# Four graph layers on eight cores: the attention's masks made by GpSimd in halves of a graph

### Which function is being tuned?

```python
# GRU part: L = 4 layers, for every graph
for i in range(L):
    hw = jnp.einsum('bnc,cd->bnd', h, weight[i])
    m = jnp.einsum('bjn,bjd->bnd', adj, hw)
    h = _gru_cell(m, h, w_ih[i], w_hh[i], b_ih[i], b_hh[i])
...
# attention part
adj = jnp.minimum(1.0, adj + jnp.eye(n, dtype=adj.dtype)[None])
mask = adj > 0
h = jnp.einsum('bnf,fu->bnu', x, W_pre)
logits = e_s[:, :, None] + e_r[:, None, :]
logits = jax.nn.leaky_relu(logits, negative_slope=0.2)
logits = jnp.where(mask, logits, neg_inf)
att = jax.nn.softmax(logits, axis=1)
out = jnp.einsum('bsr,bru->bsu', att, h)
```

### What was edited?

`mask` moves from VectorE's program to GpSimd's. It is made with the same operation, in halves of a graph (128x1024 elements in place of 128x2048), so there are four operations in place of two. They stand behind `split_hT` of steps 2, 3, 4 and 5, which is the low part that the named step reads, and each `unmask` stands behind the second half of its graph. GpSimd waits for the four transposed pieces itself.

```diff
-            def mask(s):
-
-                nc.vector.tensor_scalar(att[s][:], at[s][:], 0.0, MASKED, ALU.is_le, ALU.mult)\
-                    .then_inc(mask_ready, 1)
...
-            step(2, after_hn=[lambda: mask(X), half_masks], after_p=[lambda: centred(1, wpre, wpre_c, weights_centred)], last=[lambda: split_wg(3)])
+            step(2, after_hn=[half_masks], after_p=[lambda: centred(1, wpre, wpre_c, weights_centred)], last=[lambda: split_wg(3)])
...
-            step(4, after_hn=[lambda: mask(Y)], last=[lambda: first_times_wa(X, 1)])
+            step(4, last=[lambda: first_times_wa(X, 1)])
...
+            def mask(s, h):
+
+                ts = slice(h * HT, (h + 1) * HT)
+                if s == X:
+                    pool.wait_ge(piece_dve, HT)
+                pool.wait_ge(piece_act[s], NT if s == Y else HT)
+                nc.gpsimd.tensor_scalar(att[s][:, ts, :], at[s][:, ts, :], 0.0, MASKED, ALU.is_le, ALU.mult)\
+                    .then_inc(mask_ready, 1)
+
             def unmask(s):
 
-                pool.wait_ge(mask_ready, s + 1)
+                pool.wait_ge(mask_ready, HT * (s + 1))
...
             split_hT(2)
+            mask(X, 0)
             split_hT(3)
+            mask(X, 1)
             unmask(X)
             split_hT(4)
+            mask(Y, 0)
             split_hT(5)
+            mask(Y, 1)
             unmask(Y)
```

### Where does the old version spend its time?

The page is one execution under the profiler, slowest core; times in us unless marked ns, Lnnn a source line. Parts: engine busy times, 40 slices in busy tenths (PEclk is TensorE's granted clock), DMA queues, the critical chain, the costliest instruction groups (busy, mean ns, idle before and its releaser), DMA issues.

```text
span 120.1 us, 1825 instructions; the slowest of 8 cores (118.3 to 120.1 us)
## 1 busy us (share of the span) xinstructions
PE 109.7 (91%) x534; PEld 88.7 (74%) x534; DVE 91.0 (76%) x318; ACT 73.1 (61%) x160; POOL 35.3 (29%) x58
## 2 busy tenths in 40 slices
PE   5799999999999999999999999999895899999900
PEld 4589987767886778788878888788673588899800
DVE  0145699799898986977989979889899697367660
ACT  4373957836855575774766846774487499633620
POOL 3042287028104004321043310400521554522440
PEclk9999999999999999999999999999999999999998
DMA  2999986000000000000000000000000000000022
GB/s 88 238 264 274 330 310 88 15 0 3 0 0 0 5 0 0 0 0 0 0 0 3 0 5 0 0 0 0 0 0 0 0 8 3 0 0 0 2 86 90
DMA packets 4042, 5.44 MB, mean 45 GB/s; under 512 B 960, under 2 KB 2368, under 8 KB 4032
## 3 DMA queue, kind: packets, MB, share of 16 engines
q1 hardware_dynamic: 4032, 5.33, 15.6%
HBM read 4.80 MB, written 0.52 MB: 44 GB/s over the span
## 4 chain that ended last, share of the span: by engine, by line
PE 72%; DVE 14%; DMA 3%; POOL 3%; ACT 2%; issue 2%; POOLq 1%; DVEq 0%
PE b_u L383 4%; PE b_u L381 4%; PE b_u L382 4%; DMA a_raw_x<-in_adj 3%; PE b_t L375 3%; PE b_r L310 3%; PE b_xn L310 3%; PE b_u L391 3%; PE b_lin L474 3%; PE b_r L381 3%; PE b_r L383 3%; PE b_lin L310 3%; PE b_agg L310 3%; PE b_r L382 3%; PE b_z L381 2%; PE b_z L382 2%
## 5 line engine op out<-in xcount | busy, mean ns | idle before, releaser
L1384 POOL TENSOR_TENSOR hT_lo_y<-hT_y,hT_hi_y 128x512 fp32r<-128x512 f32 x3 | 3.9, 1291 | 19.3 <-ACT hT_hi_y L641 19.3
L724 ACT ACTIVATE ng<-rg,bih 128x512 f32<-128x512 f32 x8 | 5.8, 724 | 5.0 <-DVE rg L1017 4.9
L713 ACT ACTIVATE rg<-b_r,half_b 128x512 f32<-128x512 f32 x8 | 5.5, 690 | 5.0 <-PE b_r L383 4.9
L719 ACT ACTIVATE zg<-b_z,half_b 128x512 f32<-128x512 f32 x8 | 5.5, 689 | 4.3 <-PE b_z L383 4.3
L474 PE MATMUL b_lin<-ones,ident 128*128 128x256 f32 x16 | 6.7, 568 | 1.4 <-POOL exps L1306 1.4
L1384 POOL TENSOR_TENSOR hT_lo_x<-hT_x,hT_hi_x 128x512 fp32r<-128x512 f32 x3 | 3.9, 1289 | 14.1 <-ACT hT_hi_x L641 14.1
L1344 POOL TENSOR_TENSOR rstd_y<-ve_y,exps 128x2 f32<-128x2 f32 x6 | 4.5, 752 | 11.3 <-DVE ve_y L951 6.3
L698 ACT ACTIVATE uT_hi<-b_u 128x512 fp32r<-128x512 f32 x8 | 4.8, 600 | 4.7 <-PE b_u L383 2.7
L1012 DVE SCALAR_TENSOR_TENSOR rg<-rg,hb 128x512 f32<-128x512 f32 x8 | 5.5, 688 | 1.5 <-ACT rg L713 1.5
L381 PE MATMUL b_u<-a_hi_y,hn_hi_y 128*128 128x512 f32 x16 | 6.6, 410 | 0.0
L383 PE MATMUL b_u<-a_hi_y,hn_lo_y 128*128 128x512 f32 x16 | 6.3, 392 | 0.0
(11 more groups left out here) (367 smaller groups left out, 368.2 us busy)
## 6 DMA issues: line engine op xcount, KB each, us to landing
a_raw_x<-in_adj SPq DMA_DIRECT2D x4, 256.0 KB, 4.5
a_raw_y<-in_adj SPq DMA_DIRECT2D x4, 256.0 KB, 7.4
wiht<-in_wiht SPq DMA_DIRECT2D x1, 576.0 KB, 9.1
whht<-in_whht SPq DMA_DIRECT2D x1, 576.0 KB, 9.8
x_x<-in_x SPq DMA_DIRECT2D x1, 256.0 KB, 6.3
x_y<-in_x SPq DMA_DIRECT2D x1, 256.0 KB, 7.8
w1t<-in_w1t SPq DMA_DIRECT2D x1, 256.0 KB, 7.9
out<-xo_x SPq DMA_DIRECT2D x2, 128.0 KB, 1.7
```

The lines of the kernel that those rows point to most:

```text
L713: nc.scalar.activation(rg[:], b_r[:], ACT.Tanh, bias=half_b[:, layer, 0:1], scale=0.25)\
L719: nc.scalar.activation(zg[:], b_z[:], ACT.Tanh, bias=half_b[:, layer, 1:2], scale=0.25)\
L724: nc.scalar.activation(ng[:], rg[:], ACT.Tanh, bias=bih[:, layer, 2:3], scale=0.5)\
L1384: nc.gpsimd.tensor_tensor(hT_lo[s][:], hT[s][:], hT_hi[s][:].bitcast(F32), ALU.subtract)\
```

### How long did it take before?

| what | value |
|---|---|
| time, median of 3 runs | 121.64 us (120.79 to 122.87) |
| the profiled execution's own time, and its span | 121.84 us, 120.1 us |
| spans of the cores | 118.3 to 120.1 us |
| busy share of the span: PE, DVE, ACT, POOL | 91%, 76%, 61%, 29% |
| chain that ended last: PE, DVE, POOL | 72%, 14%, 3% |
| granted TensorE clock, core 0 | 0.996 |
| ScalarE's tanh of `b_r` in step 2, in step 4 | 47.23 to 47.92 us, 62.76 to 63.45 us |

### Faster or slower?

Change in run time: +1.4%.

The kernel with the change took 123.19 us, the median of 4 runs (122.47 to 123.98), beside 121.72 us for the kernel before (4 runs, 120.79 to 122.87): a ratio of 1.0139, 95% interval 1.009 to 1.0189, above the range of the prediction. Repeated on two other occasions, on two different chips, the same kernel gave 0.9975 (0.9941 to 1.001; 11 runs, median 121.30 us) and 1.0014 (0.9973 to 1.0054; 10 runs, median 121.96 us). The comparisons leave out runs more than 1.5% above the fastest of their kernel; with so few runs this matters: in the first one it dropped the 122.87 of before and none of the four of after.

What follows compares the result with a forecast made beforehand. The prediction took TensorE, busy throughout steps 2 and 4, to set the pace where the change acts. It summed 121.64 - 0.1 (gain) + 0 (added GpSimd work) to about 121.5 us, with a range of 120.6 to 122.6 us.

Steps and rivals of the forecast that it cites:

- TensorE sets the pace in steps 2 and 4, and freeing VectorE gives it nothing: Steps 2 and 4: TensorE, busy for all 8.26 and 7.47 us, gives back none of the sooner gate arithmetic.
- A gain of 0 to 0.4 us, likely under 0.2, counted as 0.1: Steps 2 and 4: gate arithmetic may start 0.15 and 0.29 us sooner; gain 0 to 0.4 us, likely under 0.2.
- A half costs GpSimd 2.1 to 2.6 us: Four added GpSimd operations of 1024 elements: 2.1 to 2.6 us each, fitting its idle time, so the next hT_lo stays.
- Nothing suggests that VectorE is slowed: VectorE beside GpSimd's added operations: no slowing, as its 128x512 operations take 0.69 us with GpSimd busy or idle.
- The two engines hold each other up, TensorE waits, about 125 us: SBUF contention makes hT_lo or gate arithmetic a microsecond late in three or four steps; slower by over 2%: chance 0.06.
- The sum, 121.64 - 0.1 + 0, and the range, 120.6 to 122.6 us: Whole kernel: 121.64 less 0.1 gained, plus 0 for added GpSimd work, about 121.5 us; within 2%: chance 0.90.

Runs made afterwards that it cites:

- two more halves: The kernel with the change plus two more GpSimd mask operations of 128x1024 into a dead tile, behind the low parts of steps 6 and 7: ratio 0.999 (0.9945 to 1.0035).

### Why was the prediction wrong in its range, and in what it said of VectorE?

The changed kernel first measured 1.4% slower (123.19 against 121.72 us). The main cause is scatter between executions and cores in the loading stage at the start, which the slowest of eight cores carries into the result, and not the work that the change moves. For the one of the four runs that has a trace this is shown; for the other three it is argued from the repeats. In the two first traces the GRU steps take the same time on all 16 cores, 54.0 to 54.2 us, while the slowest core after the change began them 1.1 us later (36.3 against 35.2 us): it had waited 1.16 and 1.06 us for tiles of the adjacency and then ran its next matmuls at half clock. That pair of executions is 0.85 us apart. The kernel before, run again, has a core with the same delay (a wait of 2.11 us, then half clock, a span of 121.3 us beside 117.3 on another core). Timed again, the changed kernel stood at 0.9975 (0.9941 to 1.001) and 1.0014 (0.9973 to 1.0054) of the kernel before.

Point by point:

- **TensorE sets the pace in steps 2 and 4, and freeing VectorE gives it nothing.** Right. TensorE was busy for all 8.26 and 7.47 us before and after.
- **A gain of 0 to 0.4 us, likely under 0.2, counted as 0.1.** Line 1012 did start 0.16 us sooner in step 2 and 0.31 in step 4, but the GRU steps were not shorter: nothing of the 0.1 us is seen.
- **A half costs GpSimd 2.1 to 2.6 us.** Too small: 3.65 us. The estimate took the rate of other operations, 1.10 to 1.29 us for 512 elements; a comparison followed by a multiplication goes at 3.6 ns an element, where VectorE needs 0.6. There was room all the same: GpSimd idled at least 1.29 us ahead of each low part that follows, and the one low part that moved (0.17 us later in step 2) was waiting for VectorE's result. The Trainium skill, "GPSIMD Engine Reference", section "Engine selection", calls one-input work on GpSimd roughly line-rate, in its row on an elementwise addition, multiplication or maximum; for the comparison and multiplication here that does not hold, as 3.65 us is six times VectorE's time for the same elements.
- **Nothing suggests that VectorE is slowed.** This step failed. The reason given was that VectorE's 128x512 operations take 0.69 us with GpSimd busy or idle. They did, but the trace before had no case of the sort that is held up: beside GpSimd's low parts and diagonals, each 128x512 operation that VectorE starts reads a matmul's bank (`uT_lo` from 61.00 us, 0.69 us long, beside the low part from 60.98). After the change, operations with all operands in SBUF start soon behind the halves and the diagonals. Three of the four halves had one starting 0.25 to 0.50 us behind them, and it took 0.40 to 0.66 us longer. On core 0 six operations were longer, by 0.66 (a pair of `a_lo_x`), 0.61, 0.18, 0.43, 0.40 and 0.31 us: 2.6 us, a little more than the 2.44 us that left it, and its busy time stayed at 91 us (91.0 before, 91.3 after). With VectorE's two operations kept beside GpSimd's, the kernel took 1.0073 (1.0037 to 1.0108) of the time before, 1.0 us more in the GRU steps. So the hold-ups are free only because the two masks left VectorE at the same time: they fill the slack which that made. What the removal would be worth without them was not run.
- **The two engines hold each other up, TensorE waits, about 125 us.** This was named as the strongest way to a slower time. Its first half came true and its second did not: the hold-ups are there, but no gate operation came late enough for TensorE to wait.
- **The sum, 121.64 - 0.1 + 0, and the range, 120.6 to 122.6 us.** This step failed too, and it is the one that the measured time missed. The sum puts the loading stage and the slowest of eight cores at nothing, and the range leaves about 1 us on either side, which is no more than the three known runs of the kernel before already spread (120.79 to 122.87 us). In the traced pair the loading stage alone was worth 1.1 us. Single runs of the kernel before spread from 120.77 to 124.59 us over two later occasions, 48 runs. Sets of it differed in their medians too: 122.25 of 23 runs, 121.85 of 25. The two later medians of the changed kernel, 121.30 and 121.96 us, lie inside the range.

What stays open: all four first runs of the change lay at 122.47 us or above. Of the 21 later ones 2 did. The mean of all eight spans was 119.28 us in those four, beside 118.61 and 118.94 later, and 119.19 in the first traced execution of the kernel before. The slowest cores of the four had 120.7 to 122.3 us, the slowest in that execution 120.1. So on average the cores were hardly slower; the slowest one was. Chance alone, or something on that occasion that made loads land later on one core: the traces do not tell, and only the profiled one of the four was seen inside. A cost of the change itself is held below about 0.5% by the two repeats (upper ends 1.001 and 1.0054).

### What carries over to other kernels?

On eight cores the result is the slowest core's, and here 4 us of scatter between cores arise in the first 35 us, in a kernel of 120: before a difference of 1 to 2% is explained, compare the stretch that the change touches on every core, and the mean of all spans. An operation moved to GpSimd was not free for VectorE here, though it was gone from its queue. A kernel that keeps the old copy beside the new one shows what the new one costs by itself, 1.0 us here. Take GpSimd's rate from the same kind of operation; another kind was off by a factor of 1.5.

### What was not expected of the hardware?

GpSimd's operation does not hold VectorE up for its whole length. The operation of VectorE that starts soon after a half of GpSimd's is longer by just so much that it seems to run freely from some 0.9 us after GpSimd's start. That moment, worked out as VectorE's start plus its duration less its duration in the kernel before:

| GpSimd's start, length (us) | VectorE's operation: start, length, before | released, after GpSimd's start |
|---|---|---|
| 38.69, 3.65 (the change) | pair of `a_lo_x` 38.94, 1.94, 1.28 | 39.60, 0.91 |
| 46.53, 3.64 (the change) | `half_mask` 46.82, 0.78, 0.17 | 47.43, 0.90 |
| 54.55, 3.72 (the change) | `wh_lo` 55.05, 0.95, 0.55 | 55.45, 0.90 |
| 45.75, 3.64 (VectorE's masks kept) | VectorE's mask of X 46.05, 1.81, 1.22 | 46.64, 0.89 |
| 54.24, 3.69 (VectorE's masks kept) | `wh_lo` 54.48, 1.22, 0.55 | 55.15, 0.91 |
| 61.97, 3.63 (VectorE's masks kept) | VectorE's mask of Y 62.22, 1.87, 1.22 | 62.87, 0.90 |
| 68.01, 3.69 (two more halves) | `wh_lo` 68.46, 1.00, 0.55 | 68.91, 0.90 |
| 75.73, 3.63 (two more halves) | `deg_c` 75.98, 0.81, 0.16 | 76.63, 0.90 |

Beside GpSimd's shorter `affine_select` (0.92 us from 50.24, 0.80 us from 66.02) the same sum gives 51.01 and 66.67 us, 0.15 us ahead of its end both times. Beside a small operation of GpSimd's (128x4, 1.04 us from 85.12) line 1012 took its usual 0.69 us from 85.43 on. Later operations mostly run beside a half at their usual length: line 1012, with two inputs in SBUF, took 0.69 us from 47.91 on, while the half of 46.53 to 50.17 was under way. One does not: `wpre_c`, from 49.77 us, is longer by 0.18 us, as if it were released at 49.95, 3.42 us behind that half's start and 0.22 ahead of its end. `bias_c`, of the same shape, took its usual 0.29 us beside another half (57.09 us, 2.54 behind its start). In these cases GpSimd seems to hold VectorE up near its own start and again near its end, and not between.

The Trainium skill, "SBUF — State Buffer", section "Who interferes with whom", names both sorts as contending with GpSimd, a `tensor_scalar` in a 2-port mode and an operation with two SBUF inputs, and says that the loser "fully blocks" for the whole instruction. That they contend, the traces confirm; that it lasts for the whole of a 3.65 us instruction they do not: the longest hold-up seen is 0.67 us. Why it ends at 0.9 us, and why it comes back near the end, no run here shows.
